# A graph convolution and expert kernel: degree sums brought to node tiles by TensorE, and the preparation reordered

### What is the reference?

```python
def gnn(x, edge_index, edge_weight, W1, b1, ln_g1, ln_b1, W2, b2, ln_g2, ln_b2):
    row, col = edge_index
    ew = clip(abs(edge_weight), 1e-6)
    deg = segment_sum(ew, col, num_segments=N) + 1.0
    dis = rsqrt(deg)
    h = x
    for W, b, g, be in ((W1, b1, ln_g1, ln_b1), (W2, b2, ln_g2, ln_b2)):
        xw = h @ W
        msg = (dis[row] * ew * dis[col])[:, None] * xw[row]
        agg = segment_sum(msg, col, num_segments=N) + (dis * dis)[:, None] * xw + b
        h = relu(layernorm(agg, g, be)) + h
    return h
...
x = x + gnn(layernorm(x), stack([src, dst]), edge_weight, ...)
x = x + ffn(layernorm(x), ...)   # 8 experts: bn(h @ W1 + b1), relu, bn(. @ W2 + b2), relu, @ Wo, gated
```

### What was edited?

- The degrees: TensorE transposes `deg1` (8 small transposes), VectorE splits each group's 128 sums at the place of its first node in its tile (`deg_of`), and two matmuls with a 56x25 one-hot (`to_tile`) bring both parts to their tiles. The matmuls with `shift16` and the 128x25x56 array `tsel`, made, multiplied and reduced on VectorE, are gone. `to_tile` and `first_node` come from columns of 56 rows, ahead of the last two one-hot batches.
- The numbers behind the gather places and masks (`gint`, `mask_hi`, `mask_lo`) are computed after the products are scaled. The first part of the flag goes ahead of the degrees' sums, the rest behind them.
- In `spans`, only the last columns are masked ahead of the maximum instead of the whole row.
- The conversions of the sources (`lsrc`, `srcs`) go from VectorE to ScalarE. The statistics of all input tiles come ahead of the first one-hots, ScalarE takes the second root earlier in its order, and `x_rstd(1)` follows `destinations`.
- TensorE does the first batch of degree products one pair of tiles later, and the second too.
- ScalarE clears the second half of `dense_A` right after the first. The batch norms' scales and the wait for the stored table come behind the first 7 edge one-hots and their source one-hots on VectorE.

```diff
...
@@ -294,7 +293,10 @@
     widths = pre_sb("widths", [128, 2, DG, NPART])
     flag = pre_sb("flag", [128, 4])
     deg1 = pre_sb("deg1", [16, G, 8])
-    tsel = pre_sb("tsel", [128, NT, G])
+    first_node = pre_sb("first_node", [G, 2])
+    first_int = pre_sb("first_int", [G, 2], I32)
+    to_tile = pre_sb("to_tile", [G, 2, NT])
+    deg_of = pre_sb("deg_of", [G, 2, T])
     deg = pre_sb("deg", [128, NT])
     degf = pre_sb("degf", [128, NT])
     par_st = pre_sb("par_st", [5 * NE * HALF, 2, 128])
...
@@ -724,13 +723,19 @@
         x_root(0, 0, first_half)
         for p in range(len(XP) + 2):
             if p < len(XP):
-                if XP[p][0] == first_half:
-                    x_root(1, first_half, NT)
                 x_norm(p)
             if 0 <= p - 1 < len(XP):
                 x_columns(p - 1)
             if p >= 2:
                 x_rows(p - 2)
+            if p == 1:
+                act.wait_ge(s_src_in, 32)
+                a.activation(lsrc[:, ROW:2 * ROW], lsrc[:, 0:ROW].bitcast(I32), ACT.Copy).then_inc(s_early_act, 1)
+            if p == 2:
+                x_root(1, first_half, NT)
+            if p == 8:
+                act.wait_ge(s_cols, 3)
+                a.activation(in_groups(srcs), by_column(psY[:, 0, :]), ACT.Copy).then_inc(s_srcs, 1)
         act.wait_ge(s_hn_out, 16 * len(XB))
         zeros = dense_A[:, :, :].rearrange("p j d -> p (j d)")
         hn_f = hn[:, :, :].rearrange("p j d -> p (j d)")
@@ -746,6 +751,10 @@
                     a.activation(zeros[:, n:m], hn_f[:, n:m], ACT.Copy, scale=0.0).then_inc(s_A_clear, 1)
 
         clear(0, half, half // 5)
+        act.wait_ge(s_cols, 4)
+        act.wait_ge(s_A_clear, 5)
+        clear(half, NT * DN, half // 5)
+        act.sem_inc(s_early, 1)
         act.wait_ge(s_const_in, 80)
         a.activation(bo3[:, :], bo_f[:, :], ACT.Copy).then_inc(s_bo_hi, 1)
         a.activation(wr2[:, :, 0, :], wr_f[:, :, :], ACT.Copy).then_inc(s_wr_hi, 1)
@@ -758,10 +767,6 @@
                 a.activation(agg_t[:, t, :], agg_t[:, t, :], ACT.Copy, scale=dis[:, t:t + 1]).then_inc(s_t1_act, 1)
         act.wait_ge(s_var_par, 1)
         a.activation(hid_s[:, :, :], par_T[:, :, 4, :], ACT.Sqrt, bias=eps[:, 1:2]).then_inc(s_sqrt_par, 1)
-        act.wait_ge(s_cols, 4)
-        act.wait_ge(s_A_clear, 5)
-        clear(half, NT * DN, half // 5)
-        act.sem_inc(s_early, 1)
 
         def split_piece(piece):
             t, e = piece // 4, 2 * (piece % 4)
...
@@ -929,13 +934,13 @@
         last.then_inc(s_cols, 1)
 
         def sources():
-            pe.wait_ge(s_rows, 3)
+            pe.wait_ge(s_early_act, 7)
             for c in range(C):
                 last = q.transpose(psY[:, 0, c * G:(c + 1) * G], lsrc[:, ROW + c * 128:ROW + (c + 1) * 128], ident[0:G, 0:G])
             last.then_inc(s_cols, 1)
 
         def spans():
-            pe.wait_ge(s_rows, 4)
+            pe.wait_ge(s_rows, 3)
             q.matmul(psY[:, 1, 0:2 * G + 2 * NPART * DG], ones_m[:, :], diag[:, :], start=True, stop=True).then_inc(s_cols, 1)
 
         def x_transposes(p):
...
@@ -984,19 +988,22 @@
 
         x_pairs(0, 6)
         sources()
-        x_pairs(6, 8)
+        x_pairs(6, 9)
         degrees(0)
-        x_pairs(8, 10)
+        x_pairs(9, 11)
         degrees(1)
-        x_pairs(10, len(XP))
+        x_pairs(11, len(XP))
         x_times_w(len(XP) - 1)
         spans()
         degrees(2)
         degrees(3)
         pe.wait_ge(s_deg1_sb, 1)
         for j in range(8):
-            last = q.matmul(psY[:, 1, 320:320 + G], shift16[:, 112 - 16 * j:240 - 16 * j], deg1[:, :, j],
-                            start=j == 0, stop=j == 7)
+            last = q.transpose(psY[0:G, 1, 16 * j:16 * j + 16], deg1[:, :, j], ident[0:16, 0:16])
+        last.then_inc(s_cols, 1)
+        pe.wait_ge(s_deg_split, 1)
+        for h in range(2):
+            last = q.matmul(psY[:, 1, 320:320 + NT], deg_of[:, h, :], to_tile[:, h, :], start=h == 0, stop=h == 1)
         last.then_inc(s_deg, 1)
         pe.wait_ge(s_par_in, 16 * 10)
         pe.wait_ge(s_xT_sb, len(XP))
@@ -1299,21 +1306,25 @@
             pre(v.tensor_copy(ew3[:, :, 1], wrest[:, :]))
             pre(v.tensor_tensor(ew3[:, :, 2], wrest[:, :], ew3[:, :, 1], ALU.subtract))
 
-        def sources():
-            dve.wait_ge(s_src_in, 32)
-            pre(v.tensor_copy(lsrc[:, ROW:2 * ROW], lsrc[:, 0:ROW].bitcast(I32)))
-            dve.sem_inc(s_rows, 1)
-
         def spans():
 
-            inside = ldst[:, 2 * ROW:3 * ROW]
-            pre(v.scalar_tensor_tensor(inside, dstf, NOWHERE - 1, dstf, ALU.is_lt, ALU.mult))
-            for i, (t, op) in enumerate(((dstf, ALU.min), (inside, ALU.max))):
+            for i, op in enumerate((ALU.min, ALU.max)):
                 o = i * NPART
-                pre(v.tensor_reduce(gext[:, o:o + 3], t[:, 0:6 * 128].rearrange("p (k n) -> p k n", k=3), AX.X, op))
-                pre(v.tensor_reduce(gext[:, o + 3:o + 4], t[:, 6 * 128:ROW], AX.X, op))
+                if op == ALU.max:
+                    ends = dstf[:, REST // 128 * 128:ROW]
+                    pre(v.scalar_tensor_tensor(ends, ends, NOWHERE - 1, ends, ALU.is_lt, ALU.mult))
+                pre(v.tensor_reduce(gext[:, o:o + 3], dstf[:, 0:6 * 128].rearrange("p (k n) -> p k n", k=3), AX.X, op))
+                pre(v.tensor_reduce(gext[:, o + 3:o + 4], dstf[:, 6 * 128:ROW], AX.X, op))
                 pre(v.tensor_reduce(gext[:, 2 * NPART + i:2 * NPART + i + 1], gext[:, o:o + NPART], AX.X, op))
-            dve.wait_ge(s_pool, 3)
+
+            for n, (op, mask) in enumerate(((ALU.bitwise_and, T - 1), (ALU.arith_shift_right, 7))):
+                pre(v.tensor_copy(first_int[:, 0:1], gext[:, 2 * NPART:2 * NPART + 1]))
+                pre(v.tensor_scalar(first_int[:, 1:2], first_int[:, 0:1], mask, None, op))
+                pre(v.tensor_copy(first_node[:, n:n + 1], first_int[:, 1:2]))
+            for n in range(2):
+                pre(v.tensor_scalar(to_tile[:, n, :], iota[0:G, 0:NT], float(n), first_node[:, 1:2], ALU.subtract,
+                                    ALU.is_equal))
+            dve.wait_ge(s_pool, 2)
             for i in range(2):
                 pre(v.tensor_scalar(diag[:, i * G:(i + 1) * G], ident[0:G, 0:G], gext[:, 2 * NPART + i:2 * NPART + i + 1],
                                     None, ALU.mult))
@@ -1322,13 +1333,11 @@
                                 gext[:, 0:2 * NPART].unsqueeze(2).broadcast_to([G, 2 * NPART, DG]), ALU.mult))
             dve.sem_inc(s_rows, 1)
 
-        def tiles_and_sources():
+        def tiles():
             pre(v.tensor_scalar(dint[:, :], dcol[:, :], 127, None, ALU.bitwise_and))
             pre(v.tensor_copy(dm[:, :], dint[:, :]))
             pre(v.tensor_scalar(dint[:, :], dcol[:, :], 7, None, ALU.arith_shift_right))
             pre(v.tensor_copy(tilef[:, :], dint[:, :]))
-            dve.wait_ge(s_cols, 3)
-            v.tensor_copy(in_groups(srcs), by_column(psY[:, 0, :])).then_inc(s_srcs, 1)
 
         def x_stats(b):
             s, n = XB[b]
...
@@ -1365,18 +1373,19 @@
 
         for b in range(4):
             x_stats(b)
+        dve.sem_inc(s_var_x, 1)
         x_rstd(0, 0, sum(n for _, n in XB[:4]))
+        for b in range(4, len(XB)):
+            x_stats(b)
+        dve.sem_inc(s_var_x, 1)
         destinations()
+        x_rstd(1, sum(n for _, n in XB[:4]), NT)
         weights()
         degree_onehots(0)
-        sources()
-        for b in range(4, len(XB)):
-            x_stats(b)
-        x_rstd(1, sum(n for _, n in XB[:4]), NT)
         degree_onehots(1)
-        tiles_and_sources()
+        tiles()
+        spans()
         degree_onehots(2)
-        spans()
         degree_onehots(3)
 
 
@@ -1386,25 +1395,6 @@
         for a in range(2):
             at = 2 * G + a * NPART * DG
             pre(v.tensor_copy(parts[:, a, :, :], psY[:, 1, at:at + NPART * DG].rearrange("p (k g) -> p g k", g=DG)))
-        pre(v.tensor_copy(gint[:, 0, :], gmin))
-        pre(v.tensor_scalar(gint[:, 1, :], gint[:, 0, :], 127, None, ALU.bitwise_and))
-        pre(v.tensor_copy(r, gint[:, 1, :]))
-        pre(v.tensor_scalar(gint[:, 1, :], gint[:, 0, :], 7, None, ALU.arith_shift_right))
-        pre(v.tensor_copy(tile_g, gint[:, 1, :]))
-        pre(v.tensor_scalar(mask_hi[:, :], r, iota_p[:, :], None, ALU.is_gt))
-        pre(v.tensor_scalar(mask_lo[:, :], r, iota_p[:, :], None, ALU.is_le))
-        pre(v.tensor_tensor(tile_g, tile_g, mask_hi[:, :], ALU.add))
-
-        pre(v.tensor_tensor(tsel[:, :, :], tile_g.unsqueeze(1).broadcast_to([128, NT, G]),
-                            iota[:, 0:NT].unsqueeze(2).broadcast_to([128, NT, G]), ALU.is_equal))
-        dve.wait_ge(s_deg1, DEG_BATCH)
-        for first in range(0, G, BANK_GROUPS):
-            n = min(BANK_GROUPS, G - first)
-            bank = (psE[:, 0, :], psE[:, 1, :], psY[:, 0, :])[first // BANK_GROUPS]
-            last = v.tensor_reduce(deg1[:, first:first + n, :],
```

(65 more changed lines are left out.)

### Where does the old version spend its time?

How to read it: one execution, slowest core, us unless ns; L and a number is a source line. 1 busy time by engine, 2 the same in 40 slices (tenths; PEclk the granted TensorE clock), 3 DMA queues, 4 the chain that set the end, 5 groups by cost and what they waited for, 6 DMA issues and landing times.

```text
span 1075.2 us, 16063 instructions
## 1 busy us (share of the span) xinstructions
PE 931.5 (87%) x5193; PEld 795.1 (74%) x5193; DVE 784.5 (73%) x2069; ACT 608.4 (57%) x1057; POOL 536.1 (50%) x567
## 2 busy tenths in 40 slices
PE   1960777799999899829979999999999999999987
PEld 1850656677777788728868887888888888778886
DVE  6887688866866786576786788778778867856754
ACT  3736888888982121134654555565554457466765
POOL 7502777777656777256734654366457743000000
PEclk9965999999999999959999999999999999999999
DMA  5307734443335474332313222222323331010000
GB/s 179 103 15 253 232 102 128 119 137 115 112 94 184 150 235 123 107 114 81 103 40 118 85 68 81 89 73 76 118 72 91 110 108 53 11 40 1 2 20 10
DMA packets 65424, 106.15 MB, mean 99 GB/s; under 512 B 10111, under 2 KB 49494, under 8 KB 65342
## 3 DMA queue, kind: packets, MB, share of 16 engines
q0 software_dynamic: 23520, 64.26, 20.5%
q1 hardware_dynamic: 41822, 40.87, 11.8%
HBM read 88.78 MB, written 16.31 MB: 98 GB/s over the span
## 4 chain that ended last, share of the span: by engine, by line
PE 50%; DVE 26%; ACT 11%; issue 7%; DMA 3%; POOL 2%; DVEq 1%; SPq 0%; ACTq 0%; POOLq 0%
PE psH L1167 14%; PE psE L1040 12%; PE psY L1167 6%; ACT hid L877 6%; PE psY L1060 6%; PE psH L1070 3%; PE psY L1078 3%; DVE onehot L1556 3%; DVE hid_lo L1834 2%; ACT hid_hi L880 2%; DMA ring<-table,srcs 2%; POOL ring L670 2%; DVE acc L1912 2%; PE psN L1121 2%; DVE stats L1628 1%
## 5 line engine op out<-in xcount | busy, mean ns | idle before, releaser
L670 POOL DMA_INDIRECT ring<-table,srcs x490 | 499.8, 1020 | 347.4 <-PE psE L1040 178.3
L1040 PE MATMUL psE<-ring,onehot 128*128 128x256 f32 x980 | 265.7, 387 | 44.6 <-DMA ring<-table,srcs 38.1
L877 ACT ACTIVATE hid<-psH,hid_b,hid_s 128x512 f32<-128x512 f32 (+2 forms) x224 | 162.8, 727 | 175.6 <-PE psH L1167 154.9
L1834 DVE TENSOR_TENSOR hid_lo<-hid,hid_hi 128x512 fp32r<-128x512 f32 (+2 forms) x224 | 140.1, 633 | 146.1 <-ACT hid_hi L880 145.8
L1040 PEld LDWEIGHTS psE<-ring,onehot 128*128 128x128 f32 x980 | 183.2, 192 | 77.7 <-issue 37.4
L1556 DVE TENSOR_SCALAR onehot<-iota,dm,ew 128x128 f32<-128x128 f32 x490 | 148.8, 354 | 1.7 <-issue 0.5
L880 ACT ACTIVATE hid_hi<-hid 128x512 fp32r<-128x512 f32 (+2 forms) x224 | 131.3, 586 | 7.1
L1167 PE MATMUL psY<-w_hi,hid_hi 128*128 128x256 f32 x400 | 119.6, 299 | 17.0 <-DVE hid_lo L1834 17.0
L1060 PE MATMUL psY<-early_lo,early_hi 128*128 128x100 f32 (+17 forms) x336 | 107.1, 408 | 18.6 <-DVE dense_A L1586 18.5
L1167 PE MATMUL psY<-w_lo,hid_hi 128*128 128x256 f32 x400 | 113.0, 282 | 0.0
L1167 PE MATMUL psY<-w_hi,hid_lo 128*128 128x256 f32 x400 | 112.9, 282 | 0.0
(11 more groups left out here) (266 smaller groups left out, 1487.0 us busy)
## 6 DMA issues: line engine op xcount, KB each, us to landing
ring<-table,srcs POOLq DMA_INDIRECT x490, 2.8
early_lo<-in_L_ffn_W SPq DMA_DIRECT2D x16, 256.0 KB, 8.8
hn<-in_x SPq DMA_DIRECT2D x6, 512.0 KB, 7.6
normed<-hn SPq DMA_DIRECT2D x6, 512.0 KB, 2.9
table<-agg SPq DMA_DIRECT2D x6, 512.0 KB, 5.3
h_res<-resid SPq DMA_DIRECT2D x5, 512.0 KB, 5.1
h_res<-normed SPq DMA_DIRECT2D x4, 512.0 KB, 5.3
early_lo<-table SPq DMA_DIRECT2D x1, 2048.0 KB, 9.4
```

The costliest lines, as they stand in the source:

```text
L670: p.indirect_dma_start(ring[:, m % RING, :], None, table[layer], bass.IndirectOffsetOnAxis(ap=srcs[:, col:col + 1], axis=0)).then_inc(s_ga ...
L877: a.activation(hid[:, m, 0:w], psH[:, m, 0:w], ACT.Relu, bias=hid_b[:, l, col:col + 1], scale=hid_s[:, l, col:col + 1]).then_inc(s_hid_fre ...
L1040: q.matmul(psE[:, m % 2, 0:D], onehot[:, mc % RING, :], ring[:, mc % RING, :], start=c == 0, stop=c == C - 1).then_inc(s_used, 1)
L1834: v.tensor_tensor(hid_lo[l][:, m, 0:w], hid[:, m, 0:w], hid_hi[l][:, m, 0:w].bitcast(F32), ALU.subtract).then_inc(s_hid_lo, 1)
```

### What were the times without the change?

| | |
|---|---|
| median of 3 runs | 1080.1 us |
| profiled execution, its own time | 1077.12 us |
| its span in the trace | 1075.2 us |
| TensorE clock granted over the span, share of full speed | 0.96 |
| busy: PE / DVE / ACT / POOL | 931.5 / 784.5 / 608.4 / 536.1 us |

### What was predicted before the run?

VectorE was taken to bound the kernel until the degrees' roots are known. Removing 12.3 us there and adding about 1.6, 0.6 and 0.4 us gave net 9.8 us saved; forecast 1070.5 us, range 1067 to 1076.

### Faster or slower?

The kernel now needs 0.83% less time.

The changed kernel takes 1070.95 us, the median of 5 runs (1068.57 to 1072.31), against 1080.1 us of 5 runs before (1077.26 to 1081.51). The ratio is 0.9917, with a 95% interval of 0.9901 to 0.9933: 9.0 us faster, between 7 and 11.

A forecast was written before the change was run, and what follows sets the result against it.

The forecast's parts named there:

- What bounds the stretch: Before the degrees' roots: VectorE bounds the kernel, so time saved there moves the whole edge loop and all behind it forward.
- The sum of the terms: VectorE ahead of the roots: 12.3 us removed, some operations and waiting added, net 9.8 us saved.
- wait for ScalarE's second root: VectorE ahead of the degrees' roots: the 3.14 us wait goes, as the root will be ready in time.
- narrower mask: VectorE ahead of the degrees' roots: most of the mask over whole rows goes, saving 0.9 us.
- group numbers and tsel made: VectorE ahead of the degrees' roots: group numbers and masks, 2.04 us, and the making of tsel, 1.65 us, go.
- tsel multiplied and reduced: VectorE ahead of the degrees' roots: tsel's product and reduction go, saving 3.3 us.
- first_node and to_tile added: VectorE ahead of the degrees' roots: eight tiny operations at 0.2 us each add about 1.6 us.
- deg_of added: VectorE ahead of the degrees' roots: two operations for deg_of add 0.6 us.
- wait for the last degree products: VectorE ahead of the degrees' roots: some 0.4 us of waiting is added, which nothing covers any more.
- Work behind the roots is covered: Behind the roots: group numbers, 2 us, run beside the table's stores; clearing and first edge one-hots finish before gathers land.
- The named way to a slower kernel: Early edge loop: 2.5 us batch norms and waiting weight loads give the gain back, about 1081 us; slower was given 0.03.
- The first edge matmul: TensorE at the start of the edges: its first matmul moves from 105.40 us to about 95.6 us.

### Why was the prediction right?

The forecast was 1070.5 us, in a range of 1067 to 1076, and the kernel took 1070.95 us. The step that gave the outcome held, the sum was right in kind and some 1.2 us too large, the step on the work behind the roots held for the total with one wait overlooked, and one step missed its time.

**What bounds the stretch: right, and the main cause of the outcome.** The argument was that VectorE's chain up to the roots of the degrees decides when the table is stored and when the gathers start, and that all behind it moves along. The changed kernel has its degrees 8.5 us earlier (74.14 against 82.67 us), its first gather 8.5 us earlier (90.04 against 98.54 us), and takes 9.0 us less by the ratio. With 9.6 us of idle work on VectorE put just ahead of the last operation of the degrees, and nothing else undone, the kernel took 1079.49 us, 1.001 of the kernel before with an interval of 0.9992 to 1.0028. The earlier degrees are what the change is worth.

Six traces, one of each kernel, show how fixed the way from the degrees to the gathers is (start times in us; the ratio is of the runs' times, to the kernel before):

| kernel | degrees | first gather | group 20 taken | ratio |
|---|---|---|---|---|
| before | 82.67 | 98.54 | 309.75 | 1 |
| changed, with 9.6 us of idle work ahead of the degrees | 83.73 | 99.54 | 310.26 | 1.001 |
| changed, degrees brought to their tiles on VectorE | 78.51 | 94.33 | 306.21 | 0.9961 |
| changed, order of the first half as before | 76.72 | 92.57 | 303.59 | 0.995 |
| changed, batch norms and clearing as before | 74.66 | 90.54 | 300.02 | 0.993 |
| changed | 74.14 | 90.04 | 300.53 | 0.9917 |

From the degrees to the first gather it is 15.8 to 15.9 us in all six. From there to the twentieth group it is 209.5 to 211.9 us, a spread of 2.4 us, where the degrees differ by 9.6 us.

The chain of waits of the changed kernel shows the links (start us, length us, what):

```profile
74.14 0.26 DVE deg L1462
...
76.11 4.51 ACT agg L767 x11
...
83.62 5.34 DMA table<-agg
...
90.04 1.19 POOL ring L669
```

The scaling of the table by the roots, the issue of the last stores by SyncE (80.82 to 83.57 us), the store and the first gather follow one upon the other.

**The sum of the terms: right in kind, 9.8 us forecast, 8.5 us measured.** The forecast took the degrees to be earlier by what leaves VectorE's chain, less what is added to it. Read from the two traces, the terms are:

| term | forecast | measured |
|---|---|---|
| cast of the sources off VectorE | 0.75 | 0.75 |
| wait for ScalarE's second root | 3.14 | 2.64 (0.50 is left) |
| narrower mask | 0.9 | 0.66 |
| group numbers and tsel made | 3.7 | 3.7 |
| tsel multiplied and reduced | 3.3 | 3.3 |
| second copy of the sources | 0.5 | 0.5 |
| first_node and to_tile added | -1.6 | -1.6 |
| deg_of added | -0.6 | -0.55 |
| wait for the last degree products | -0.4 | -0.48 |

The forecast terms as listed add up to 9.7 us, not 9.8, and the measured ones to 8.9. The mis-sized terms are the mask, which still works on 256 columns, and the root, which was said to be ready in time and still costs 0.50 us. ScalarE reaches it only at 30.04 us, as it first waits 1.63 us for TensorE's products of the first pair of tiles:

```profile
29.55 0.60 ACT L710 ACTIVATE agg<-psH 128x512 f32<-128x512 f32 x1 [1.63 <-PE psH L967]
```

Together the two terms are 0.7 us. The remaining 0.4 us between 8.9 and 8.5 lies in a wait of 0.25 us behind the statistics and in operations that took longer than their like in one kernel and not in the other, some 0.3 us net. The largest part is the tsel route: with it put back alone the degrees came 4.4 us later and the kernel took 1077.33 us. With the order of the first half alone put back they came 2.6 us later, and it took 1074.99 us.

**Work behind the roots is covered: right for the total.** It was argued that the group numbers, the batch norms and ScalarE's clearing run beside the stores and gathers. With the batch norms and the clearing back at their old places the kernel took 1072.6 us, 0.993 of the kernel before against 0.9917 with the whole change, and the intervals overlap; the first group of edges was taken only 0.2 us later than with the whole change, though TensorE stood idle for 1.84 us there until ScalarE's first dense one-hot was ready. The group numbers were not put back in that run; in the changed kernel the gather places made from them are written at 82.78 us, and the store of the table ends only at 88.96 us. The named way to a slower kernel, that batch norms and weight loads hold up the early loop and its pace gives the gain back, came about in part: the loads that wait for the batch norms do slow the gathers of the first group, as the next step shows, but what that costs was made up by the fifth group.

**The first edge matmul: missed.** It was forecast at 95.6 us, by taking the sum off its time before; it ran at 93.11 us. The step that failed was to take a gather's landing time as fixed. Before, TensorE started 6.9 us after the first gather's issue (98.54 to 105.40 us), after the change 3.1 us (90.04 to 93.11). The bulk loads set the difference: the copy of the table into SBUF was issued 0.2 us ahead of the first gather before, and is issued 5.4 us behind it now (SyncE's timeline, before and after):

```profile
98.33 0.36 SPq L518 DMA_DIRECT2D early_lo<-table  x1
```
```profile
95.39 0.36 SPq L520 DMA_DIRECT2D early_lo<-table  x1
```

In the four kernels with a part put back or the idle work added the copy was issued 1.8 to 5.3 us behind the first gather, and TensorE started 3.05 to 3.13 us after that gather in each of them; only where the copy went first did it take 6.9 us. The windows after the change show the load in the DMA share, the next to last column:

```profile
90.00:95.00 5.00, 1.89 (x6) 1.65 (x7) 4.76 (x22) 4.72 (x14) 4.03 (x4) 0.50 0.38 117
95.00:100.00 5.00, 3.15 (x12) 2.62 (x10) 4.09 (x19) 3.07 (x8) 3.79 (x4) 0.74 0.71 219
100.00:105.00 5.00, 2.71 (x8) 2.21 (x8) 0.00 (x0) 0.85 (x2) 3.78 (x5) 0.60 1.03 288
```

As soon as the DMA engines are full, TensorE waits again, for 2.74, 1.39 and 0.93 us, and the gather that ends the last of these waits took 8.18 us:

```profile
97.83 8.18 DMA ring<-table,srcs
```

Of the 12.3 us that the first matmul had gained, 5.6 were so lost within the first group: the 3.8 us beyond the degrees' lead and 1.8 us more. The fifth group was taken 8.4 us earlier again, the lead of the degrees. The first matmul's time was a poor measure of the gain, and the error did not reach the total. With the batch norms back ahead of the one-hots the bulk loads came 3.1 us earlier (92.32 us), and the first group was taken within 0.2 us of the same time; whether the loop would gain if they came later was not tried.

The Trainium skill says in "DMA: Bandwidth & Descriptors", section "Queues, rings and completion order", that each DMA engine takes turns between the queues that have work for it, packet by packet. By that rule a gather issued into a bulk load is stretched, but need not wait for the load's end. The trace agrees: from the first gather's issue to TensorE's start it was 3.1 us at a DMA share of 0.38, the later gather took 8.18 us at 1.03, and it landed at 106.0 us, while the copy issued at 95.39 us took 12.6 us to land.

### What carries over to other kernels?

Find the one chain that ends in a store on which the next stage waits, and price a change by what it takes off that chain; with several parts moved at once the sum of starts and ends along the engine gave the shift of the degrees within 1.3 us. Check the gain at milestones far into the next stage, not at its first instruction: here the first matmul said 12.3 us, the first finished group 6.7, and the groups from the fifteenth on 9.2, until the granted clock moved them. And an idle delay put at the suspected point of an otherwise unchanged kernel is the cheapest test of whether that point carries the gain.

### What was not expected of the hardware?

Some VectorE operations took far longer than their like, and those shown here while GpSimd was cleaning input tiles. The timeline of VectorE and, below it, of GpSimd after the change:

```profile
28.07 1.07 DVE L1299 CAST bcol<-dint 128x392 bf16<-128x392 int32 x1
...
29.58 0.36 DVE L1301 CAST acol<-dint 128x392 bf16<-128x392 int32 x1
...
34.22 1.23 DVE L1306 CAST ew<-wrest 128x392 bf16<-128x392 f32 x1
```
```profile
13.42 22.85 POOL L621 TENSOR_SCALAR hn<-hn 128x1024 f32<-128x1024 f32 x7 [7.67 <-DVEq L1351]
```

Two casts of the same shape take 1.07 and 0.36 us, and which one is hit changed: before the change the cast to bcol took 0.36 us and that to acol 1.07. GpSimd was in its cleaning from 13.42 to 36.27 us here, so all of these lie within it; in the kernel before, the long ones at 23.70, 24.81 and 42.27 us lie in its two cleaning stretches, 13.54 to 28.25 and 35.86 to 44.12 us. Two runs moved a piece of GpSimd's work, and a long operation with it. With the order of the first half put back, GpSimd's next work began at 71.54 us (72.78 us in the changed kernel), and an operation of the flag beside it took 0.71 us instead of 0.21 (VectorE and GpSimd of that run):

```profile
71.62 0.71 DVE L1418 TENSOR_SCALAR parts<-parts 128x96 f32<-128x96 f32 x1
```
```profile
71.54 0.72 POOL L636 TENSOR_TENSOR bo_f<-bo_f,bo 8x256 f32<-8x256 f32 x1 [22.38 <-ACT bo L753]
```

With the clearing put back the same GpSimd work began at 66.04 us, and the operation at 66.11 us took 0.72 us instead of 0.22. No run took GpSimd's work away, and nothing here tells which operation beside it is hit. The Trainium skill says in "SBUF — State Buffer", section "SBUF: two separate sides", that GpSimd and some VectorE operations take a shared pair of ports as an exclusive lock for a whole instruction; the traces agree in so far as the long operations named here occur beside GpSimd's.

The granted clock of TensorE was 0.50, 1.2 of 2.4 GHz, while it stood idle ahead of the edges, and the first edge matmuls ran at it (1.19 us for two, 0.62 at full clock), in both kernels. Apart from 1.00 between 98 and 101 us in the changed kernel it came back to 1.00 only at 111 to 112 us in both, though the edges began 12.3 us earlier after the change. Later drops, such as 0.66 for 5 us at 360 us behind a stretch in which TensorE was busy for 2.19 of 5 us, came in the changed kernel and not at the same work in the kernel before, and moved the lead by 1.7 us. The profiled execution of the kernel before had the same stretch (TensorE busy for 2.20 of the 5 us from 365 us) and kept a clock of 1.00; the traces of the four other kernels all dropped there, to 0.64 to 0.88. Single runs of one kernel differ by 2 us or more, which is why effects of 1 to 2 us were left undecided here.
